# The shared expert's tiles, one round of experts earlier

**Trace summary.** How to read it: one execution, slowest core, us unless ns; L and a number is a source line. 1 busy time by engine, 2 the same in 40 slices (tenths; PEclk the granted TensorE clock), 3 DMA queues, 4 the chain that set the end, 5 groups by cost and what they waited for, 6 DMA issues and landing times.

```text
span 817.6 us, 10899 instructions
## 1 busy us (share of the span) xinstructions
PE 669.3 (82%) x3552; PEld 337.9 (41%) x3552; DVE 299.5 (37%) x678; ACT 155.5 (19%) x349; POOL 167.7 (21%) x145
## 2 busy tenths in 40 slices
PE   4879899898988783899988887978987987988940
PEld 2344444444444352445534433534434433434510
DVE  2367889798897855211111110111111101110100
ACT  2122241322314112111111011111011111111110
POOL 1321313212142120213121121121121121210110
PEclk9969898898989956899999999999999999999985
DMA  8920510101102047799999999999999999999945
GB/s 264 410 79 13 178 49 0 48 4 44 40 8 95 13 154 252 239 293 314 325 314 305 326 308 308 353 325 311 350 331 323 363 321 325 359 311 368 303 101 101
DMA packets 60879, 182.47 MB, mean 223 GB/s; under 512 B 7058, under 2 KB 7186, under 8 KB 60218
## 3 DMA queue, kind: packets, MB, share of 16 engines
q1 hardware_dynamic: 50890, 158.06, 55.0%
q0 software_dynamic: 9968, 24.14, 13.8%
HBM read 165.27 MB, written 18.87 MB: 225 GB/s over the span
## 4 chain that ended last, share of the span: by engine, by line
DMA 50%; PE 21%; DVE 13%; issue 8%; ACT 3%; POOL 1%; SPq 0%; DVEq 0%; POOLq 0%; ACTq 0%
DMA ring<-in_w_down 10%; DMA work<-in_w_down 9%; DMA work<-in_w_gate 8%; DMA ring<-in_w_up 8%; DMA ring<-in_w_gate 8%; PE bank L1130 7%; DMA work<-in_w_up 6%; PE bank L1342 3%; PE bank L1125 3%; PE bank L1148 3%; PE bank L1252 2%; DVE work L963 1%; DVE st_h L821 1%; ACT work L662 1%; DMA out<-work,list_out 1%
## 5 line engine op out<-in xcount | busy, mean ns | idle before, releaser
L1130 PE MATMUL bank<-wmem,work 128*120 128x512 f32 x256 | 120.6, 625 | 0.9 <-ACT work L635 0.9
L1085 DVE COPY work<-bank 128x256 f32<-128x256 f32 x32 | 13.6, 424 | 276.1 <-PE bank L1350 276.1
L577 POOL DMA_INDIRECT out<-work,list_out x32 | 50.9, 1592 | 303.0 <-ACT work L742 186.2
L1342 PE MATMUL bank<-work 128*64 128x352 f32 x488 | 80.5, 469 | 19.2 <-DMA work<-in_w_up 12.3
L1342 PE MATMUL bank<-ring,work 128*64 128x352 f32 x512 | 82.0, 463 | 16.9 <-DMA ring<-in_w_up 14.5
L1252 PE MATMUL bank<-wmem,work 128*120 128x352 f32 x256 | 82.4, 477 | 0.9 <-DVE work L975 0.9
L1130 PEld LDWEIGHTS bank<-wmem,work 128*120 128x120 f32 x256 | 48.0, 195 | 60.1 <-issue 59.3
L531 POOL TENSOR_TENSOR work<-work,seen 120x480 f32<-120x480 f32 x32 | 46.0, 1466 | 120.9 <-ACT work L662 120.9
L1342 PEld LDWEIGHTS bank<-ring,work 128*64 128x64 f32 x512 | 40.3, 137 | 61.3 <-issue 43.3
L1148 PE MATMUL bank<-wmem,work 128*120 128x512 f32 x128 | 60.3, 617 | 5.9 <-issue 3.0
L1342 PEld LDWEIGHTS bank<-work 128*64 128x64 f32 x488 | 38.6, 138 | 61.7 <-issue 46.3
(11 more groups left out here) (131 smaller groups left out, 697.5 us busy)
## 6 DMA issues: line engine op xcount, KB each, us to landing
ring<-in_w_gate SPq DMA_DIRECT2D x32, 704.0 KB, 7.3
ring<-in_w_up SPq DMA_DIRECT2D x32, 704.0 KB, 6.3
work<-in_w_up SPq DMA_DIRECT2D x31, 704.0 KB, 5.7
work<-in_w_gate SPq DMA_DIRECT2D x30, 704.0 KB, 7.2
ring<-in_w_down SPq DMA_DIRECT2D x32, 512.0 KB, 5.6
work<-in_w_down SPq DMA_DIRECT2D x31, 512.0 KB, 5.3
ring<-in_w_down SPq DMA_DIRECT2D x16, 384.0 KB, 7.0
work<-in_w_down SPq DMA_DIRECT2D x15, 384.0 KB, 6.5
```

The lines of the kernel that those rows point to most:

```text
L577: nc.gpsimd.indirect_dma_start(out=out, out_offset=bass.IndirectOffsetOnAxis(ap=list_out[:, q:q + 1], axis=0), in_=ys[q], in_offset=None, ...
L1130: ins = pe.matmul(b[0:TILE, 0:cols], of[:, c, :], w[:, c, :], start=(c == 0), stop=(c == n - 1))
L1342: ins = pe.matmul(bank[b][CAP * h:CAP * h + CAP, 0:I], xgT[i][:, c, CAP * h:CAP * h + CAP], w[h][:, c, :], start=(c == 0), stop=(c == KH - 1))
```

**Timings so far.**

| what | before |
|---|---|
| time, median of 3 runs (lowest to highest) | 820.86 us (818.09 to 825.34) |
| the profiled execution's time, its span | 819.23 us, 817.6 us |
| TensorE matmul busy | 669.3 us, 82% of the span |
| DMA queue of the weights | 158.06 MB, 55.0% of 16 engines' span |
| the chain that ended last: DMA, TensorE, VectorE | 50%, 21%, 13% |
| shared gate and up products (L1252), 8 tiles | 256 matmuls, 82.4 us |
| shared down products (L1267), 8 tiles | 96 matmuls, 44.4 us |
| busy share of the DMA engines, 360 to 375 us | 0.83 |
| busy share of the DMA engines, 480 to 530 us | 1.00 |

**Task.**

```python
h = L0_tok(x)                                   # 960 tokens, 512 values each
h = h + L0_attn(layernorm(h))                   # causal attention, squared scores
x = layernorm(h)
topk_w, topk_i = top_k(softmax(x @ gate_w.T), 6)
# for each expert e, over the (at most 64) tokens that chose it:
y_e = (silu(x_e @ w_gate[e]) * (x_e @ w_up[e])) @ w_down[e]      # 512 -> 352 -> 512
y = sum over the six of topk_w * y_e
shared = (silu(x @ sw_gate) * (x @ sw_up)) @ sw_down             # 512 -> 704 -> 512
out = h + y + shared
```

**Patch.** In round r the shared expert's tile r + 1 goes through instead of tile r. Round 0 gets tile 1, and the last round has no tile. On TensorE, ScalarE and VectorE the tile's steps keep their places among the steps of the pairs; on GpSimd the add of the tile stays before the scatter of the round's last pair. VectorE copies the columns of a tile one round earlier.

```diff
             def expert_turn(q, pair, r, more):                        # GpSimd
-                first = isinstance(pair, int) and r == 0
-                shared = q == ROUND - 1 and not first
+                shared = q == ROUND - 1 and not (isinstance(pair, int) and r == ROUNDS - 1)
                 if shared:
-                    add_shared(r, pair)
-                tiles = 1 if first else r + shared
+                    add_shared(r + 1, pair)
+                tiles = ROUNDS if isinstance(pair, int) and r == ROUNDS - 1 else r + 1 + shared
...
             def expert_turn(q, p, r):                                 # ScalarE
-                first = isinstance(p, int) and r == 0
-                if q == ROUND - 1 and not first:
-                    s_result(r)
+                last = isinstance(p, int) and r == ROUNDS - 1
+                if q == ROUND - 1 and not last:
+                    s_result(r + 1)
...
                 if q == 0:
-                    s_gated(r, 0)
+                    s_gated(r + 1, 0)
                 elif q == 1:
-                    s_turned(r, 0)
-                    s_gated(r, 1)
+                    s_turned(r + 1, 0)
+                    s_gated(r + 1, 1)
                 elif q == 2:
-                    s_turned(r, 1)
+                    s_turned(r + 1, 1)
...
-                if q < 2 and (looped or r > 0):                       # VectorE
-                    s_gated(r, q)
-                if q == 1 and (looped or 0 < r < TILES - 1):
-                    columns(r + 1)
+                if q < 2 and (looped or r < ROUNDS - 1):
+                    s_gated(r + 1, q)
+                if q == 1 and (looped or r < ROUNDS - 2):
+                    columns(r + 2)
...
             def expert_turn(q, p, r):                                 # TensorE
...
+                last = not looped and r == ROUNDS - 1
...
-                if q == ROUND - 1 and (looped or r > 0):
-                    s_down(r, 1)
+                if q == ROUND - 1 and not last:
+                    s_down(r + 1, 1)
                 inner(q, p)
...
-                if q < ROUND - 1 and (looped or r > 0):
+                if q < ROUND - 1 and not last:
                     if q == 0:
-                        s_gate_up(r, 0)
+                        s_gate_up(r + 1, 0)
                     elif q == 1:
-                        s_inner(r, 0)
-                        s_gate_up(r, 1)
+                        s_inner(r + 1, 0)
+                        s_gate_up(r + 1, 1)
                     else:
-                        s_inner(r, 1)
-                        s_down(r, 0)
+                        s_inner(r + 1, 1)
+                        s_down(r + 1, 0)
```

More of the change, by code:

```diff
@@ L772, in expert_turn @@
                 result(q, p)
-                if first:
+                if last:
                     return
                 if q == 0:
-                    s_gated(r, 0)
+                    s_gated(r + 1, 0)
                 elif q == 1:
-                    s_turned(r, 0)
-                    s_gated(r, 1)
+                    s_turned(r + 1, 0)
+                    s_gated(r + 1, 1)
                 elif q == 2:
-                    s_turned(r, 1)
+                    s_turned(r + 1, 1)
             s_gated(0, 0)
```

**Outcome.** Slower: a run takes 1.2% more time than it did.

| | before | after |
|---|---|---|
| median (lowest to highest), 4 runs each | 819.48 us (813.79 to 825.34) | 827.01 us (823.94 to 834.18) |
| the profiled execution's time, its span | 819.23 us, 817.6 us | 823.94 us, 822.3 us |
| TensorE matmul busy | 669.3 us | 669.7 us |
| queue of the weights | 158.06 MB | 158.06 MB |

The changed kernel is slower: ratio 1.0119, 95% interval 1.0076 to 1.0163. Ten more runs of it beside nineteen of the kernel before gave 1.0094 (1.0059 to 1.0129). The work is the same; its place is not.

The account below looks back on a forecast made before the run. The prediction took the experts to be bound by the loads of their weights from the first round on. It summed 820.9 + 10.3 - 8.0 = 823.2, with a little more traffic 823.3 us, range 817.5 to 829.

Parts of the forecast that it names:

- a little for more traffic: Stretch full of loads: slightly more traffic falls into it, taking the sum of 823.2 to 823.3 us.
- the tile in round 0 holds back the stream of weight loads: Round 0: shared work ahead of pair 3's product starts pair 5's loads later and moves the chain of loads, +10.3 us.
- +10.3 us: Round 0, ahead of pair 3's product: two shared halves of 4.90 us each and transposes of 0.47 us.
- only what stands ahead of pair 3's product counts: Round 0: the rest of the tile delays later pairs, but their buffers were free well before, so nothing more was counted.
- the whole tile's 17 us: Round 0, strongest way to slower: later buffers come free too late, giving 830 us; slower by over 1% had chance 0.12.
- the gain in the tail: Last round without its tile: shared products and the tile's add go, the merge behind stays, -8.0 us.
- The add between the last two scatters: Last round: the tile's add, with GpSimd's wait, goes from between the two last scatters, 5.05 us saved.
- 2.9 us of shared products ahead of pair 30's down product: Last round: 2.58 us of shared down product and a few transposes go, 2.9 us saved.
- whether pair 31's result is ready: Last round, at the last two scatters: pair 31's own result was said to be ready by then; no separate size.

**Why the prediction was right and wrong.**

It forecast a change within 1%, at 823.3 us: 820.9 + 10.3 for a shared tile in round 0 - 8.0 for the end without one, and a little for more traffic. Measured were 827.01 us, inside the range of 817.5 to 829, and a ratio of 1.0119 (1.0094 in ten more runs): slower, where it had seen no clear change. The kernel is slower because the tile in round 0 holds the loads back by 8.70 us and the end gives back no more than 4.7.

**The main cause of the loss, as the prediction had it: the tile in round 0 holds back the stream of weight loads.** The weights of pair 5 go into the buffer that TensorE frees with pair 3's gate and up product. With a shared tile in round 0 the gate of pair 5 is issued 37.16 us after that of pair 3 instead of 28.46, and in the gap the DMA engines stand at 0.13 busy instead of 0.81 (368 to 378 us). From about 425 us before, 449 us after, TensorE waits for weights again and again and the DMA engines are at 0.99 to 1.02 in the windows of 100 us from 420 to 720 us, so nothing makes the gap up: the last up weights land at 781.34 us instead of 771.69. With no tile in round 0 and none in the last round the kernel took 816.21 us beside 825.30 for the changed kernel: 9.1 us by the medians for the tile in round 0.

**Its size, +10.3 us, was 1.6 us too large.** Two shared halves of 4.90 us and 0.47 us of transposes were added up as if TensorE had been busy throughout. Before, it waited 0.48 us ahead of each of those down products for VectorE's copy; the shared products fill these waits, and the busy times overlap a little (4.90 us are 4.73 in the chain). The trace shows 8.70 us.

**That only what stands ahead of pair 3's product counts was right.** With five of the six down matmuls of the tile left out in round 0 the kernel was not faster (828.05 us beside 825.30, gates of pairs 3 and 5 again 37.16 us apart). With most of its gate and up products left out in the first half the gates were 33.61 us apart and the time 1.0015 of the kernel before; in both halves, 30.06 us and 0.9985. So neither the whole tile's 17 us, which the prediction had named as the strongest way to slower, nor the add that moved into the loads' stretch has to be called on.

**The step that failed is the gain in the tail: -8.0 us was -4.7.** It is the time from the last up weights to the issue of the merge, and it had two parts. The add between the last two scatters was right: put at 5.05 us, its going took 4.84 us out (10.55 us between the scatters' issues before, 5.71 after). The other, 2.9 us of shared products ahead of pair 30's down product, was worth nothing. The queue loads pair 30's down weights behind pair 31's gate and up; without the shared work TensorE only came to them sooner and waited 2.67 us, so that the product started 1.22 us earlier, and then took 1.32 us longer. From the last up weights to the next scatter it took 11.46 us before and 11.57 us after. The prediction had asked whether pair 31's result is ready, and not when pair 30's weights land. Leaving out the last round's tile alone, in the kernel before, brought 0.9951, some 4 us, not 8. Even -4.7 is the best case: in six traces without a tile in the last round (the changed kernel twice, the kernel before without that tile, and the three with parts of tile 1 left out) the tail took 23.49 to 25.59 us, 2.6 to 4.7 less than the 28.19 before and 3.6 less on the mean; with a tile in round 0 and one in the last round it took 27.6.

**Behind that wait the clock was lower too.** Pair 30's down product took 4.13 us instead of 2.81, with a mean granted clock of 0.71 from 787 to 792 us, so part of it at 1.2 GHz, after TensorE had stood idle for weights; before, with shared products between, the clock was 1.00 from 774 to 782 us. In all six traces without a tile in the last round this product waited 2.5 to 3.5 us for its weights and took 4.13 to 5.39 us; in the two with one it took 2.75 and 2.81. The Trainium skill's page "TensorE: Matmul & The Clock Gate" (section "HAM oscillation — how this bites in real kernels") says that waits for a DMA between short batches of matmuls make the next batch start at the low clock; at 787 us this trace agrees. It does not happen after every such wait: at 756.90 us in the same trace a down product took 2.80 us after a wait of 2.79.

With the measured terms the sum is 8.5 (the issue of pair 5's gate on the traces' own clocks) + 1.2 (the stream of loads) - 4.7 = +4.95 us, the difference of the two traces. Over ten runs the median is some 5.6 us above that of the kernel before and the ratio says 7.7 us (4.8 to 10.6); the first four runs say more. A rest of about 3 us, near what the runs can tell, was not traced to anything; with the mean tail of the six traces, -3.6, it would be 1.6. Nor is the 1.2 us shown to be the change's own: from the gate of pair 5 to the last up weights the stream took 400.5 to 408.2 us in the eight traces.

**That the median lies inside the range is partly luck.** The cost put 1.6 us too high made up for part of the gain put at least 3.3 us too high.

**What to carry to other kernels.**

Where a stage is bound by loads, ask of every piece of work that is moved into its first turns whether it stands ahead of the instruction that frees the next buffer: ahead of it, it cost nearly its full length here (8.70 us of 10.3) to the end of the stage; behind it, it cost nothing that showed. Work taken out of the end gives back only what no load covers: before counting it, look up when the weights of the next product land. An even spread over the rounds is no aim in itself; the products of a tile in the last round here hid under loads that had to be waited for anyway, and only its add did not.

**What was not expected.**

TensorE busy without a break is no good sign by itself. In 360 to 378 us its busy time rose from 17.05 to 18.00 us of 18, and just there the changed kernel lost its time, since the DMA share fell from 0.86 to 0.39. The Trainium skill's page "Perfetto Trace Analysis" (section "Optimization Strategies") makes it the general goal to keep the matmul engine as highly used as possible; in this stretch the measurement went the other way.

The delay at the head is very steady: the gates of pairs 3 and 5 were 37.16 us apart in all four traces that have the full gate and up products of a tile in round 0 (and 28.46 and 28.47 us in the two without a tile), while the whole times of one kernel varied by more than 1% from run to run.
